# Issuing GpSimd's indirect table stores two per head instead of one in a fused attention and mixture-of-experts kernel

## The edit

GpSimd issues two table stores at a head, beginning with head 2, until at most one is left, and an odd last one at the head after. With 11 stores, heads 2 to 6 issue two each and head 7 one; with the 9 of the last batch, heads 2 to 5 issue two and head 6 one. Stores, their order and their data stay as they are.

```diff
                             if n == 2:
                                 copy_entries(b, sent)
-                            if 2 <= n < 2 + sent:
-                                send(n - 2)
+                            if 2 <= n <= sent // 2 + 1:
+                                send(2 * n - 4)
+                                send(2 * n - 3)
+                            if n == sent // 2 + 2 and sent % 2:
+                                send(sent - 1)
```

## What the kernel has to compute

```python
xn = layernorm(x)
# attention, 16 heads, band of +-64 tokens
q, k, v = split(xn @ Wqkv + bqkv)
scores = einsum('bhid,bhjd->bhij', q, k) * 16 ** -0.5
scores = where(abs(i - j) <= 64, scores, -big)
attn = einsum('bhij,bhjd->bhid', softmax(scores), v) @ Wout + bout
# experts, top 2 of 8
logits = xn @ router_w + router_b
gate = softmax(where(in_top_2(logits), logits, -1e30))
h = relu(einsum('td,edh->eth', xn, w1) + b1)
y = einsum('eth,ehd->etd', h, w2) + b2
out = x + attn + einsum('etd,te->td', y, gate)
```

## Where the time went without the edit

| what | value |
|---|---|
| time, median of 3 runs (lowest, highest) | 994.36 us (993.34, 994.61) |
| the profiled execution: own time, span | 993.34 us, 991.6 us |
| busy: PE, DVE, ACT, POOL | 93%, 84%, 76%, 49% |
| granted TensorE clock, mean | 0.976 |
| table stores (L666) | 64, first at 222.4 us, last at 486.5 us, median 991 ns |
| L1203, accumulating indirect stores of the expert stage | 78, mean 1880 ns |
| first copy out of `rows` in the expert stage (L1180) | 515.59 us |

### Profiler output for the unedited kernel

The page is one execution under the profiler, slowest core; times in us unless marked ns, Lnnn a source line. Parts: engine busy times, 40 slices in busy tenths (PEclk is TensorE's granted clock), DMA queues, the critical chain, the costliest instruction groups (busy, mean ns, idle before and its releaser), DMA issues. The chain is left out here.

```text
span 991.6 us, 27570 instructions
## 1 busy us (share of the span) xinstructions
PE 924.5 (93%) x7688; PEld 891.9 (90%) x7688; DVE 828.3 (84%) x2174; ACT 751.8 (76%) x2015; POOL 484.2 (49%) x680
## 2 busy tenths in 40 slices
PE   3999899999999999999939999999999999999993
PEld 2788788989999999999938999999999999999993
DVE  5876699998888888888827999888999888898984
ACT  3666699898989999999916776777777677777763
POOL 4000023235555555464524665566666556666655
PEclk9999799999999999999978999999999999999997
DMA  3889532434353626262415222222212222222210
GB/s 117 290 287 300 171 87 66 149 108 149 106 163 92 190 64 191 70 195 72 126 55 160 37 38 43 39 35 40 33 33 44 48 42 42 39 39 42 33 22 21
DMA packets 73990, 96.06 MB, mean 97 GB/s; under 512 B 15389, under 2 KB 48800, under 8 KB 73824
## 3 DMA queue, kind: packets, MB, share of 16 engines
q1 hardware_dynamic: 56640, 77.96, 25.6%
q0 software_dynamic: 17312, 17.67, 11.1%
HBM read 63.70 MB, written 35.53 MB: 100 GB/s over the span
## 5 line engine op out<-in xcount | busy, mean ns | idle before, releaser
L937 ACT ACTIVATE weights_qkv<-weights_qkv,low 128x256 f32<-128x256 f32 (+1 forms) x512 | 240.9, 484 | 1.7 <-DVE low L748 1.7
L1309 ACT ACTIVATE hid<-ps_experts,b_s 128x256 f32<-128x256 f32 x312 | 131.1, 473 | 125.8 <-PE ps_experts L1374 112.6
L1203 POOL DMA_INDIRECT out<-y,target x78 | 146.6, 1880 | 119.3 <-DVE y L1278 107.3
L1026 PE MATMUL ps_attend<-pt,v_m 128*80 128x256 f32 (+7 forms) x1536 | 187.4, 271 | 1.7
L759 DVE TENSOR_TENSOR pt<-ps_attend,pt 128x512 fp32r<-128x512 f32 (+1 forms) x256 | 158.7, 621 | 36.1 <-ACT pt L950 31.2
L1389 PE MATMUL ps_experts<-w_hi,h_hi 128*128 128x256 f32 x624 | 177.3, 284 | 0.0
L1374 PE MATMUL ps_experts<-xgt_hi,w_hi 128*128 128x256 f32 x624 | 174.2, 279 | 1.7 <-DVE xgt_lo L1239 1.7
L1374 PE MATMUL ps_experts<-xgt_hi,w_lo 128*128 128x256 f32 x624 | 174.5, 280 | 0.0
L1026 PEld LDWEIGHTS ps_attend<-pt,v_m 128*80 128x80 f32 (+3 forms) x1536 | 171.2, 162 | 3.5 <-issue 3.5
L1374 PE MATMUL ps_experts<-xgt_lo,w_hi 128*128 128x256 f32 x624 | 174.0, 279 | 0.0
L1389 PE MATMUL ps_experts<-w_hi,h_lo 128*128 128x256 f32 x624 | 173.9, 279 | 0.0
(11 more groups left out here) (163 smaller groups left out, 2164.2 us busy)
## 6 DMA issues: line engine op xcount, KB each, us to landing
weights_qkv<-in_w SPq DMA_DIRECT2D x15, 1024.0 KB, 7.2
qk_hi<-weights_qkv SPq DMA_DIRECT2D x16, 512.0 KB, 3.8
qk_lo<-weights_qkv SPq DMA_DIRECT2D x16, 512.0 KB, 4.6
q_st<-qk_hi SPq DMA_DIRECT2D x128, 64.0 KB
k_st<-qk_hi SPq DMA_DIRECT2D x128, 64.0 KB
weights_qkv<-in_x SPq DMA_DIRECT2D x8, 512.0 KB, 5.0
xn_rows<-weights_qkv SPq DMA_DIRECT2D x8, 512.0 KB, 5.6
k_st<-qk_lo SPq DMA_DIRECT2D x64, 64.0 KB
```

Source lines behind the costliest of these rows:

```text
L937: ins = act.activation(wt[:, ring, at_tile(i)], wt[:, ring, at_tile(i)], ACT.Exp, bias=low[:, ring, i:i + 1], scale=-1.0, accum_out=total[ ...
L1026: ins = pe.matmul(ps[0:rows, bank_o, o:o + z - a], v_m[:, ring, vv, t, 0:rows], w[:, a:z], start=(j == 0 and t == 0 and p == 0), stop=(j = ...
L1203: pool.indirect_dma_start(out_tokens, bass.IndirectOffsetOnAxis(ap=target[:, h:h + 1], axis=0), y[:, h], None, bounds_check=T - 1, oob_is_ ...
L1309: ins = act.activation(hid[:, n % 2, j], ps[:, bank_h[n], j * ROWS:(j + 1) * ROWS], ACT.Relu, bias=b1[:, ds(e * FC + 2 * n + j, 1)])
```

## A guess before measuring

The prediction took the attention head's pace of 2.86 us to be set by engines other than GpSimd, so the change added 0 us in each of six batches: 994.2 us, between 992.8 and 995.6.

## On the chip

Slower: a run takes 1.3% more time than it did.

The changed kernel takes 1006.5 us (1004.72 to 1008.41) against 994.49 us for the kernel before on the same chip, a ratio of 1.013 with a 95% interval of 1.0103 to 1.0156. It is slower by some 12 us. The profiled execution has a span of 1005.4 us against 991.6 us.

A forecast was written before the change was run, and what follows sets the result against it.

The forecast's parts named there:

- GpSimd has slack, so a second store is free: Attention stage: GpSimd waited 79.3 us for TensorE, 56 times, between 222 and 490 us; 0 us for each of six batches.
- A head with two stores takes 2.78 us of GpSimd, under the head's pace of 2.86: GpSimd at heads 2 to 6: one store takes 1.62 us, a second adds about 1.16, so the delay doesn't grow.
- The way to slower: Stores back to back block each other, 1.88 us each; some 5 us in six batches, 1,024 us; slower had chance 0.09.
- The last batch: Stores end some 10 us earlier, rows table loads near 479 instead of 488.61; first used at 515.59, so no gain.

## Afterwards

### Why the prediction was wrong

**The main cause.** The change puts GpSimd's indirect stores 1.3 us apart over five heads. They leave in pairs, with 1.6 to 2.7 us between the pairs. While they go out so closely, the other engines start late behind work that TensorE has finished: VectorE stood idle for up to 2.0 us at a time and GpSimd for up to 0.9, and ScalarE started up to 1.9 us after the transposes instead of 0.64 to 0.83. The attention stage, in which TensorE, VectorE and ScalarE wait for one another head by head, passes that on. From batch 2 on it took 297.05 us instead of 283.07. These measurements show the cause. With the stores of before and a further indirect store at heads 2 to 6 alone, the stage took 298.37 us. With a further plain transfer from the same queue instead it took 283.02. With the changed kernel's own stores held 1.6 us apart by 0.37 us of filler it took 288.25, and with a filler so short that they stayed 1.3 us apart 296.45.

**GpSimd has slack, so a second store is free.** This was the step of the prediction that failed: it priced the stores by GpSimd's own time only, and set 0 us on the path for each batch, where 2.1 us was measured in most. The slack itself was there. One microsecond of filler work at heads 2 to 6, with the stores left as before, took 993.04 us against 993.18, and in the changed kernel TensorE never waited for GpSimd's values tile; nor did it with 0.37 us of filler between the two stores of a pair, where GpSimd's heads took 3.17 us. But the stores act on the others by another way than by making GpSimd late.

**A head with two stores takes 2.78 us of GpSimd, under the head's pace of 2.86.** It took 2.88 us (two clears of `v_m` at 222.74 and 225.62), as a second indirect store starts 0.30 us after the first ends and not 0.17. The pace was that of a single head; over a batch of the kernel before it is 2.99 us (47.77 for 16 heads). Both are small misses that don't matter: with GpSimd's heads filled to 3.17 us TensorE still didn't wait for it.

**The way to slower.** The prediction named, with a small chance, stores that block each other and take 1.88 us each, at a cost of some 30 us. The direction came true and the mechanism did not: the stores stayed at 0.99 us, and what was held up was the other engines, for 14 us.

**The last batch.** That loading the table earlier gains nothing held. The load came 18.8 us ahead of the last head's tile (490.0 against 508.80) instead of 8.3 (488.61 against 496.93), and nothing got shorter; the last batch lost 0.8 us.

**Batch 2** lost 4.9 us, 2.8 more than the next ones. The waits there left TensorE idle for half of the time from 236 to 239 us, and then its clock fell to half. The stretches of the changed kernel (length, busy us and instructions of PE, PEld, DVE, ACT and POOL, granted clock, DMA share, GB/s):

```profile
236.00:239.00 3.00, 1.49 (x13) 1.49 (x14) 2.17 (x12) 2.90 (x11) 0.76 (x3) 0.98 0.77 243
239.00:242.00 3.00, 3.00 (x17) 3.00 (x17) 2.35 (x10) 2.16 (x9) 1.63 (x4) 0.50 0.91 294
```

A granted clock of 0.50 is the lower level, 1.2 GHz. No other batch of the stage shows it, and the kernel before has 1.00 from 220 to 265 us. With a further indirect store of 128 entries at heads 2 to 6 the clock fell at the same place (0.58 from 238 to 241 us) and batch 2 took 53.36 us; with the small clear between the changed kernel's stores it stayed at 1.00 from 236 to 242 us and batch 2 took 50.08, hardly more than the next ones. But with the further store cut to 32 entries batch 2 took 51.53 without such a fall. So the clock is a part of what batch 2 lost beyond the others; how large a part is open.

**What stays open** is by what path close indirect stores delay the others. The trace calls the releaser "remote" and shows neither the completion of a store nor the way of a signal. The entries are not it: a quarter of them in the second store left 13.6 of 15.3 us. Nor is it the number of packets: the 30 further transfers added 960 packets to GpSimd's queue whether they were indirect with 128 entries, indirect with 32, or plain (18,272 against 17,312), and the plain ones cost nothing. By the Trainium skill (DMA: Bandwidth & Descriptors, "SWDGE vs HWDGE vs iDMA"), transfers issued from GpSimd have their descriptors computed by software on that engine and appended to rings in SBUF, for direct and indirect ones alike. No row here shows the rings. So this common path doesn't by itself tell why the further indirect stores cost 15.3 us and the further plain ones nothing (283.02 us).

### What to carry to other kernels

Slack of the issuing engine is not the whole price of a DMA: where four engines hand work to one another every microsecond, indirect stores from GpSimd 1.3 us apart cost 2 us a batch, though each took 1 us of an engine that was half idle. Leave them one to a head, which was the best arrangement measured here; other work of that engine between them saved nearly two thirds of the loss and left 5.2 us. Moving them together into a "free" stretch is what hurts. A filler of the same length in the place of the moved operation tells in one run whether it is the engine's time that counts.

### What the runs showed of the hardware that was not expected

- Over five heads, indirect stores from GpSimd in pairs 1.3 us apart hold up work on VectorE, ScalarE and GpSimd that depends on TensorE, with VectorE idle for up to 2.0 us, and cost 14.0 us in the stage. With pairs at every other head, those at heads 2, 4 and 6 cost nothing (25.4 us to head 8, as before) and those at heads 8 and 10 cost 1.2 us a batch. Indirect stores 2.2 us apart or more with plain stores between cost nothing (283.02 us).
- A store of 32 entries (0.88 us on GpSimd) costs the stage nearly as much as one of 128 (0.97 us): 13.6 us against 15.3.
- A plain store of the same 128 rows of 8 bytes takes 0.58 us on GpSimd, and one more of it at each of five heads left the stage at 283.02 us.
- In the changed kernel the sync engine's transfers come later as well: next to a pair of stores, two loads of the query and key stacks were issued 0.75 us apart (283.11 and 283.86) where 0.5 us is usual (279.21 and 279.71). The same is seen in batches 4 to 6 (332.92 and 333.71, 382.73 and 383.50, 432.57 and 433.33).
